# Cross-attention of a perceiver layer: from one head pair at a time with queries on the partitions to groups of four head pairs with keys on the partitions

## The chip, the cores and the metric

The kernel runs on one core of a Trainium2 chip. The metric is the device time of one execution in microseconds; less is better. Times in this document are microseconds unless marked ns. The engines are called by the names of the profile: PE is TensorE (matmuls), PEld its weight loads, DVE is VectorE, ACT is ScalarE, POOL is GpSimd, SP is SyncE, which only issues DMAs here.

## The reference

```python
# x (8, 64, 256), ctx (8, 1601, 256); 16 heads of 64
x = x + xattn(layernorm(x), ctx, ctx)     # the part that is changed
x = x + attn(layernorm(x))                # softmax over the queries' axis, 64 tokens
x = x + ffn(layernorm(x))                 # silu(gate) * up, int weights / 127

def xattn(Q, K, V):
    q = (Q @ WQ).reshape(N, ql, 16, 64); k = (K @ WK)...; v = (V @ WV)...
    compat = einsum('nqhk,nlhk->nhql', q, k) / sqrt(64)
    weights = softmax(compat, axis=3)                     # over the 1601 keys
    attn = einsum('nhqk,nkhv->nqhv', weights, v).reshape(N, ql, 1024)
    return attn @ WO + bO
```

## The kernel before, in words

Neither kernel makes k or v. The scores of a head are (q WK^T) ctx^T, so q is first multiplied by the head's WK^T (`q_by_wk`), and the result `qp` is multiplied by the transposed context `ctxT`. In the same way the probabilities are multiplied by the context itself (`ctxs`), and only the small result by WV (`by_wv`). Two heads of 64 queries make one tile of 128 rows, a pair; 8 pairs by 8 batches are G = 64 steps.

Products that need precision are made of three f32r matmuls: each operand is split into a high part (ACT copies it to f32r) and a low part (DVE subtracts the high part from the original), and high by high, high by low and low by high are summed. Products written as plain f32 run as several passes; the profile shows each as two MATMUL records.

One step t of batch b, queries on the partitions:

- the scores of the next step, four PSUM banks of 400 or 402 keys (`scores_chunk`, six matmuls each, with `qp` as weights and `ctxT` as what streams, line 1047 of the profile);
- row maximum by DVE over free elements (`max_first`, `max_last`, L721, L726, L728), exponential by ACT straight from PSUM with the row's bias and the row sum for nothing (`exps`, L467, L469), `rowsum` and `rinv` on columns of one element (`sums`, L733, L736);
- the probabilities of this step, 128 queries by 1601 keys, are transposed by PE in 13 blocks (`probs_transposes`, L1032), in a ring of two PSUM banks; ACT and DVE split each bank into `probsT` (`t_hi` L457, `t_lo` L707);
- the second product: per block of 128 keys one matmul of 512 columns (probsT high by both parts of `ctxs`, L1140) and one of 256 (probsT low by ctxs high, L1142);
- `o_finish` and `o_scale_lo` normalise, `o_transposes` (L1055) turns the result, `by_wv` (L1062) multiplies by WV, `heads_low` and `heads_high` store.

POOL splits the context of the batch after next (`split`, L352 and L357: one copy and one subtraction of 128 x 3072 and one each of 65 x 256), when the second products of a batch are done. SP reloads `raw` once per batch. In steps 6 and 7 of a batch the context of the next batch is transposed between other work (`ctx_transposes`, L1022). Each engine's order is written out by hand; engines meet only by semaphores, and an engine that waits holds back all that is behind the wait in its own order.

The stages after cross-attention (output projection, self-attention, feed forward) keep their instructions, apart from where the weight transposes and the split of the heads stand.

Of the kernel before, what the change touches and what calls it, by code (L numbers as in the profile page):

```python
# [12 lines left out]
P = 128  # L13
# [4 lines left out]
def perceiver_layer(nc, x, ctx, WQ, WK, WV, WO, bO, q_w, q_b, k_w, k_b, v_w, v_b, l_w, l_b,  # L18
# [5 lines left out]

# [11 lines left out]
    G = NB * NT  # L36
# [3 lines left out]
    NC = 4  # L40
    CW = (SL - 1) // NC
    CL = (NC - 1) * CW
    SLP = NC * CW + 2
# [3 lines left out]
    assert NC * CW + 1 == SL and CW % 2 == 0 and SQ == DH and 0 < JR < P and NT == 8  # L47

    GROUPS = [(0, 4), (4, 8), (8, 12), (12, NJ)]
    CTG = [(0, 2), (2, 4), (4, 6), (6, 8), (8, 10), (10, 11), (11, 12), (12, NJ)]  # L50
    NG, NCT = len(GROUPS), len(CTG)
    RING = NT * NG + NCT
    CT_STEP = NT - 2
    CT_AT = (0, 1, 5, 8, 11)
    CT_EARLY = len(CT_AT)
    CT_NEED = [next(i for i, c in enumerate(CTG) if c[1] * P >= min((n + 1) * CW + 2 * (n == NC - 1), JF * P + 1)) + 1
               for n in range(NC)]

# [3 lines left out]
    def sb(name, shape, dt=F32, at=None):  # L62
# [4 lines left out]
        if at is None:  # L67
# [4 lines left out]
    ident = sb("ident", [P, P])  # L72
    xs = sb("xs", [P, NI, D])
# [18 lines left out]
    xn_at = place[0]  # L92
    xn = sb("xn", [P, NI, D])
    xnT = sb("xnT", [P, 2, KD, TOK], F32R)
    heads_at = place[0]
    headsT = sb("headsT", [P, NT, TOK])
    WQs = sb("WQs", [P, KD, HD], at=heads_at)
    WKs = sb("WKs", [P, KD, HD], at=heads_at + 4 * KD * HD)
    WVs = sb("WVs", [P, KD, HD])
    WVs_end = place[0]  # L100
    wo_at = place[0]
    WKT = sb("WKT", [P, NT, D])
    WOs = sb("WOs", [P, NT, D], at=wo_at)
    qbd_at = place[0]
    qbd = sb("qbd", [P, NT, NB, P])
    work_at = place[0]
    ctxT = sb("ctxT", [P, 2, KD, SLP], F32R)
    probs = sb("probs", [P, 2, SL])
    probsT = sb("probsT", [P, 2, NJ, P], F32R)
    qp = sb("qp", [P, 2, KD, P], F32R)  # L110
    o_lo = sb("o_lo", [P, D])
    o_sb = sb("o_sb", [P, D])
    oT = sb("oT", [P, KD, P])
    raw_at = place[0]
    raw = sb("raw", [P, NJ, D])
    ctxs_at = place[0]
    ctxs = sb("ctxs", [P, 2, NJ, 2, D], F32R)
# [4 lines left out]
    s1_at = ctxs_at + 4 * NJ * 2 * D  # L122
    WQp = sb("WQp", [P, 2, KD, HD], F32R, at=s1_at)


    nat = [sb("nat0", [P, NT, D], at=xn_at), sb("nat1", [P, NT, D], at=raw_at), sb("nat2", [P, NT, D], at=raw_at + W4),
           sb("nat3", [P, KD, HD], at=wo_at)]
    WOp = sb("WOp", [P, 2, NT, D], F32R, at=raw_at + 2 * W4)
    wp = [sb(f"wp{n}", [P, 2, KD, HD] if n < 3 else [P, 2, NT, D], F32R,
             at=(qbd_at if n < 2 else work_at) + (n % 2) * 2 * W4) for n in range(4)]  # L130
    headsP = [sb("headsP0", [P, NT, TOK], F32R, at=work_at + 4 * W4),
              sb("headsP1", [P, NT, TOK], F32R, at=raw_at + 4 * W4)]
# [3 lines left out]
    fp = [sb("fp0", [P, 2, KD, HID], F32R, at=work_at + 4 * W4),  # L136
          sb("fp1", [P, 2, KD, HID], F32R, at=work_at + 4 * W4 + 2 * F4),
          sb("fp2", [P, 2, NM, D], F32R, at=work_at)]
    q2_at = (work_at + 4 * W4 + 4 * F4 + 31) // 32 * 32
# [3 lines left out]
    att = sb("att", [P, 2, 2 * NT, SQ], at=wo_at)  # L143
    heads2 = sb("heads2", [P, 2, NT, TOK], F32R, at=qbd_at)
# [3 lines left out]
    assert WVs_end - heads_at >= 3 * F4 + 4 * HD and q2_at >= raw_at and q2_at + 8 * W4 <= s1_at + 4 * NJ * 2 * D  # L148
    assert raw_at + 4 * W4 <= s1_at and gate_at + 24 * HT <= q2_at + 8 * W4
# [8 lines left out]
    with ExitStack() as es:  # L158
        ps = es.enter_context(nc.psum_tensor("ps", [P, 8, 512], F32))
        SC, TP, ACC, MISC = 0, 4, 6, 7  # L160
        QB = [SC, SC + 1, SC + 2, SC + 3, SC, SC + 1, ACC, TP + 1]
        XT = [TP, SC, SC]
# [5 lines left out]
        def sem(name):  # L168
# [7 lines left out]
        ident_zeroed, ident_ready, pads_zeroed, qbd_zeroed, q2_zeroed = (  # L176
            sem("ident_zeroed"), sem("ident_ready"), sem("pads_zeroed"), sem("qbd_zeroed"), sem("q2_zeroed"))
# [9 lines left out]
        ring_filled, ring_hi, ring_freed = sem("ring_filled"), sem("ring_hi"), sem("ring_freed")  # L187
        scores_filled, row_max, neg_max, exp_done, sum_done, rinv_ready = (
            sem("scores_filled"), sem("row_max"), sem("neg_max"), sem("exp_done"), sem("sum_done"), sem("rinv_ready"))
        av_filled, olo_ready, o_ready = sem("av_filled"), sem("olo_ready"), sem("o_ready")  # L190
        ot_filled, ot_copied, vp_filled, vp_low, vp_high = (
            sem("ot_filled"), sem("ot_copied"), sem("vp_filled"), sem("vp_low"), sem("vp_high"))
        qp_filled, qp_hi, qp_ready = sem("qp_filled"), sem("qp_hi"), sem("qp_ready")
        ctx_hi, ctx_lo, ctx_ready = sem("ctx_hi"), sem("ctx_lo"), sem("ctx_ready")
# [51 lines left out]
        def ct_base(b):  # L246

            return 0 if isinstance(b, int) and b == 0 else b * RING - NG

        def t_base(b, t, last):  # L250

            return NCT + b * RING + t * NG + (NCT if t > CT_STEP and not last else 0)

        def ring_bank(n):

            return TP + n % 2
# [6 lines left out]
        def wt_bank(n):  # L263
            return n if n < 4 else 4 + n % 4

        def batches(eng, step):

            for t in range(NT):
                step(0, t, True, False)
            with eng.Fori(1, NB - 1) as b:  # L270
                for t in range(NT):
                    step(b, t, False, False)
            for t in range(NT):
                step(NB - 1, t, False, True)
# [3 lines left out]
        def _(sp):  # L278
# [14 lines left out]
            sp.wait_ge(ring_filled, NCT)  # L293
            sp.wait_ge(ctx_ready, 1)
            load_raw(1)
            with sp.Fori(2, NB) as b:
                sp.wait_ge(ring_filled, ct_base(b - 1) + NCT)
                sp.wait_ge(ctx_ready, b)
                load_raw(b)

            sp.wait_ge(ring_filled, ct_base(NB - 1) + NCT)
            sp.wait_ge(ctx_ready, NB)
            sp.wait_ge(av_filled, NT * (NB - 1))
# [4 lines left out]
            sp.wait_ge(qp_filled, G)  # L308
            sp.dma_start(WOs[:], WO.rearrange("(t p) n -> p t n", p=P)).then_inc(wo_loaded, 16)

            sp.wait_ge(vp_filled, G)
# [3 lines left out]
            sp.wait_ge(wo_ready, 1)  # L315
            sp.dma_start(nat[3][:], l_w.rearrange("(k p) n -> p k n", p=P)).then_inc(nat3_loaded, 16)
# [9 lines left out]
        def _(pool):  # L326
            pool.memset(ident[:], 0.0).then_inc(ident_zeroed, 1)
            pool.wait_ge(ident_zeroed, 1)
            pool.affine_select(out=ident[:], in_=ident[:], compare_op=ALU.not_equal, fill=1.0, base=0,
                               pattern=[[-1, P]], channel_multiplier=1).then_inc(ident_ready, 1)  # L330
            pool.memset(ctxT[:, :, :, SL:SLP].bitcast(F32), 0.0).then_inc(pads_zeroed, 1)
            for half in range(2):
                lo, hi = half * DH, half * DH + DH

# [6 lines left out]
            def split(b):  # L341
# [7 lines left out]
                for n, (j0, j1, rows) in enumerate(parts):  # L349
                    if n:  # L350
                        pool.wait_ge(ctx_hi, 2 * b + 1)
# [1033 lines left out]
```

## Time and profile before

| what | value |
|---|---|
| median of 3 runs | 917.06 us (916.78 to 918.88) |
| the profiled execution | 918.22 us, span of its instructions 916.0 us |
| mean granted TensorE clock | 0.998 of full speed |
| busy: PE, DVE, ACT, POOL | 889.8, 522.4, 441.4, 126.6 us |

Busy is time in which an engine had an instruction of its own under way; matmuls overlap, so the mean duration of one is longer than the distance to the next. The distance is read from the chain of work that ended last, which gives the share of each matmul, or from a window of the timeline.

### The profile page before, as it was taken

The numbers are of one execution on the slowest core, as the hardware profiler recorded it, in microseconds if no ns is written. First come the engines' busy times: TensorE is split into PE (matmuls) and PEld (weight loads), VectorE is DVE, ScalarE is ACT, GpSimd is POOL, SyncE is SP. The second block draws the span as 40 slices with busy tenths as digits, with TensorE's granted clock in tenths as the row PEclk, the third lists the DMA queues.
The fourth block names the chain that finished last, engine by engine and source line by source line (L and its number), as shares of the span: only waits on it lengthen the run. The fifth ranks groups of instructions, "written<-read, shape, count | busy, mean of one in ns | idle before, by whom it ended". The sixth has DMA issues, their size and how long they took to land.

```text
span 916.0 us, 16004 instructions
## 1 busy us (share of the span) xinstructions
PE 889.8 (97%) x5978; PEld 832.3 (91%) x5978; DVE 522.4 (57%) x1068; ACT 441.4 (48%) x999; POOL 126.6 (14%) x51
## 2 busy tenths in 40 slices
PE   6999999999999999999999999999999999999878
PEld 5899999999999999999999999999999998888778
DVE  6655555555555555565556555555555555678875
ACT  5544544444444544454445444554454444555542
POOL 6600030002200130004000400040000002370000
PEclk9999999999999999999999999999999999999999
DMA  7200010002000100010001000010004001040000
GB/s 244 74 1 1 1 72 1 1 1 73 0 0 0 72 0 0 0 72 0 0 0 68 3 0 0 10 61 0 0 0 138 1 1 47 21 154 1 2 1 24
DMA packets 14193, 26.17 MB, mean 29 GB/s; under 512 B 2760, under 2 KB 12240, under 8 KB 13136
## 3 DMA queue, kind: packets, MB, share of 16 engines
q1 hardware_dynamic: 11504, 25.18, 7.9%
q10 hardware_dynamic: 2656, 0.53, 0.3%
q8 instruction: 23, 0.38, 0.2%
q14 instruction: 10, 0.08, 0.0%
HBM read 25.18 MB, written 0.52 MB: 28 GB/s over the span
## 4 chain that ended last, share of the span: by engine, by line
PE 91%; DVE 6%; ACT 2%; issue 1%; DMA 0%; ACTq 0%; DVEq 0%
PE ps L1047 31%; PE ps L1140 21%; PE ps L1142 11%; PE ps L1032 10%; PE ps L967 6%; PE ps L1038 3%; PE ps L1062 3%; PE ps L1022 2%; PE ps L1055 2%; DVE heads L882 1%; PE ps L1342 1%; DVE xn L658 1%; DVE fp L814 1%; DMA xs<-in_x_dram 0%; PE ps L1161 0%
## 5 line engine op out<-in xcount | busy, mean ns | idle before, releaser
L1047 PE MATMUL ps<-ctxT,qp 128*128 128x400 f32 (+1 forms) x1536 | 333.9, 358 | 0.2
L1140 PE MATMUL ps<-ctxs,probsT 128*128 (+2 forms) x832 | 309.5, 409 | 0.0
L1047 PEld LDWEIGHTS ps<-ctxT,qp 128*128 128x128 f32 x1536 | 264.1, 189 | 4.8 <-DVE ctxT L700 1.9
L1142 PE MATMUL ps<-ctxs,probsT 128*128 (+2 forms) x832 | 231.9, 279 | 0.0
L707 DVE TENSOR_TENSOR probsT<-ps,probsT 128x512 fp32r<-128x512 f32 (+1 forms) x256 | 150.2, 587 | 126.5 <-ACT probsT L457 125.4
L1140 PEld LDWEIGHTS ps<-ctxs,probsT 128*128 128x128 f32 (+1 forms) x832 | 156.6, 188 | 29.2
L457 ACT ACTIVATE probsT<-ps 128x512 fp32r<-128x512 f32 (+1 forms) x256 | 131.9, 516 | 86.9 <-PE ps L1032 86.0
L1142 PEld LDWEIGHTS ps<-ctxs,probsT 128*128 128x128 f32 (+1 forms) x832 | 157.4, 189 | 0.0
L1032 PE MATMUL ps<-ident,probs 128*128 128x128 f32 (+1 forms) x832 | 132.8, 273 | 2.1 <-issue 1.2
L1032 PEld LDWEIGHTS ps<-ident,probs 128*128 128x128 f32 (+1 forms) x832 | 102.1, 140 | 11.9 <-issue 1.8
L467 ACT ACTIVATE probs<-ps,negmax 128x1200 f32<-128x1200 f32 x64 | 80.8, 1262 | 61.2 <-DVE negmax L728 61.2
L352 POOL CAST ctxs<-raw 128x3072 f32 (+3 forms) x16 | 25.2, 1575 | 516.6 <-PE ps L1142 501.3
L721 DVE TENSOR_REDUCE rowmax<-ps 128x1 f32<-128x1200 f32 x64 | 89.5, 1398 | 2.2 <-PE ps L1047 2.2
L733 DVE TENSOR_TENSOR rowsum<-expsum 128x1 f32<-128x1 f32 x64 | 15.7, 245 | 112.7 <-ACT probs L469 112.6
L741 DVE SCALAR_TENSOR_TENSOR o_sb<-ps,rinv,o_lo 128x256 f32<-128x256 f32 x64 | 31.0, 484 | 78.9 <-ACT o_lo L476 78.9
L476 ACT ACTIVATE o_lo<-ps,rinv 128x256 f32<-128x256 f32 x64 | 30.4, 475 | 80.2 <-PE ps L1142 79.5
L357 POOL TENSOR_TENSOR ctxs<-raw,ctxs 128x3072 f32 (+3 forms) x16 | 60.3, 3771 | 2.5 <-POOL ctxs L352 1.1
L481 ACT ACTIVATE oT<-ps 128x256 f32<-128x256 f32 x64 | 24.7, 386 | 64.4 <-PE ps L1055 64.4
L700 DVE TENSOR_TENSOR ctxT<-ps,ctxT 128x512 fp32r<-128x512 f32 (+1 forms) x64 | 35.7, 572 | 26.5 <-ACT ctxT L451 26.2
L485 ACT ACTIVATE headsT<-ps 64x64 f32 (+1 forms) x64 | 13.9, 217 | 73.3 <-PE ps L1062 73.3
L451 ACT ACTIVATE ctxT<-ps 128x512 fp32r<-128x512 f32 (+1 forms) x64 | 32.1, 506 | 31.1 <-PE ps L1022 30.3
L1062 PE MATMUL ps<-oT,WVs 128*128 128x128 f32 x256 | 38.9, 274 | 0.4 <-ACT oT L481 0.4
(101 smaller groups left out, 912.7 us busy)
## 6 DMA issues: line engine op xcount, KB each, us to landing
raw<-in_ctx_dram SPq DMA_DIRECT2D x8, 1536.0 KB
WKs<-in_L_xattn_WK_dram SPq DMA_DIRECT2D x4, 256.0 KB, 5.6
WQs<-in_L_xattn_WQ_dram SPq DMA_DIRECT2D x4, 256.0 KB, 6.5
WVs<-in_L_xattn_WV_dram SPq DMA_DIRECT2D x1, 1024.0 KB, 11.9
nat<-in_L_attn_q_w_dram SPq DMA_DIRECT2D x1, 1024.0 KB, 5.6
nat<-in_L_attn_k_w_dram SPq DMA_DIRECT2D x1, 1024.0 KB, 8.2
nat<-in_L_attn_v_w_dram SPq DMA_DIRECT2D x1, 1024.0 KB, 10.5
WOs<-in_L_xattn_WO_dram SPq DMA_DIRECT2D x1, 1024.0 KB, 5.2
```

Source lines behind the costliest of these rows:

```text
L357: pool.tensor_tensor(ctxs[0:rows, b % 2, j0:j1, 1, :], raw[0:rows, j0:j1, :], ctxs[0:rows, b % 2, j0:j1, 0, :].bitcast(F32), ALU.subtract) ...
L457: act.activation(probsT[0:rows, 0, j0:j1, :].rearrange("p j n -> p (j n)"), ps[0:rows, ring_bank(i), 0:(j1 - j0) * P], ACT.Copy).then_inc( ...
L467: act.activation(probs[:, par, 0:CL].rearrange("p (c n) -> p c n", c=NC - 1), ps[:, SC:SC + NC - 1, 0:CW], ACT.Exp, bias=negmax[:, par:par ...
L700: dve.tensor_tensor(ctxT[:, 1, :, j0 * P:j0 * P + w], src, ctxT[:, 0, :, j0 * P:j0 * P + w].bitcast(F32), ALU.subtract).then_inc(ring_free ...
L707: dve.tensor_tensor(probsT[0:rows, 1, j0:j1, :].rearrange("p j n -> p (j n)"), ps[0:rows, ring_bank(i), 0:(j1 - j0) * P], probsT[0:rows, 0 ...
L721: dve.tensor_reduce(rowmax[:, par, 0:1], ps[:, SC:SC + NC - 1, 0:CW], AX.XY, ALU.max)
L967: ins = pe.matmul(out, left(a, k), right(c, k), start=(k == 0 and a + c == 0), stop=(k == n - 1 and a == 1))
L1032: ins = pe.transpose(ps[0:r, ring_bank(i), c:c + P], probs[:, t % 2, j * P:j * P + r], ident[:])
L1047: ins = pe.matmul(ps[:, SC + n, 0:w], qp[:, a, k, :], ctxT[:, c, k, n * CW:n * CW + w], start=(r == 0), stop=(r == len(order) - 1))
L1062: ins = pe.matmul(ps[:, MISC, 0:P], WVs[:, k, t * P:(t + 1) * P], oT[:, k, :], start=(k == 0), stop=(k == KD - 1))
L1140: pe.matmul(ps[:, ACC, :], probsT[0:r, 0, j, :], ctxs[0:r, b % 2, j, :, :].rearrange("p a d -> p (a d)"), start=(j == 0), stop=False)
L1142: ins = pe.matmul(ps[:, ACC, 0:D], probsT[0:r, 1, j, :], ctxs[0:r, b % 2, j, 0, :], start=False, stop=(j == NJ - 1))
```

## The change

The pairs are taken four at a time (TG = 4): NG = 16 groups, two for each batch. Keys lie on the partitions from the start.

- `scores(g, j)` makes, for one block j of 128 keys, the scores of 512 rows (4 pairs) in one PSUM bank: six matmuls of 512 columns with `ctxT` as weights and `qp` as what streams. 13 blocks per group, the last with 65 keys, in a ring of three banks. No probabilities are transposed, and `o_transposes` is gone too.
- ACT copies each bank to SBUF (`keep_scores`, 128 x 512). DVE keeps a running maximum over the blocks (`tile_max`: both inputs in SBUF, 512 elements). PE transposes it (`max_transposes`, 4), DVE reduces it to one maximum per row (`row_max`), PE broadcasts it over the partitions (`max_broadcast`, 4).
- The blocks are then worked in 7 chunks of two (the last of one, 65 rows): DVE subtracts the maximum in place (`shift`, one input in PSUM, 1024 elements), ACT makes the exponential in place (`exps`), ACT copies the high part (`probs_hi`), DVE writes the low part over the values (`probs_lo`, both inputs in SBUF).
- The row sums are no longer a by-product of the exponential: POOL adds the chunks (`sums`: five additions of 1024 elements, one on 65 rows of 512, and a last one of 512), PE sums over the partitions with a matrix of ones (`sum_partitions`, plain f32, 512 columns), DVE inverts 128 x 512 (`invert_sums`).
- `second_product(g, c)`: 12 matmuls of 512 columns for a chunk. `normalize` multiplies 2 x 512 elements from PSUM by `rinv`; `by_wv` takes the group's 8 products at once.
- POOL splits the context in four pieces per batch, in place of whole, into a single buffer, each when the second product has passed that piece (`av_done`), and builds the block diagonal of the queries for each group (`block_diagonal`).
- The loops over batches are unrolled. The buffers are laid out anew; of the tail the order of the first weight transposes, the head splits and a few loads changes.

The order of each engine in one group (this is what the prediction's steps walk through):

```diff
+            # scalar engine
+            def group(g):
+                more, far, turn = g < NG - 1, g < NG - 2, g % 2 == 0 and g < NG - 2
+                for j in range(NJ):
+                    if more:
+                        keep_scores(g + 1, j)
+                    if j in (1, 3, 5, 7):
+                        exps(g, 3 + j // 2)
+                    if j == 3 and g > 0:
+                        heads_low(g - 1)
+                    if j in (8, 9, 10):
+                        probs_hi(g, j - 8)
+                for n in range(NCH):
+                    if turn:
+                        ctx_split_hi(g // 2 + 1, n)
+                    if n < 4:
+                        probs_hi(g, 3 + n)
+                    if far and n in (2, 3):
+                        qp_split_hi(g + 2, n - 2)
+                    if more and n in (2, 3, 4):
+                        exps(g + 1, n - 2)
...
+            # vector engine
+            def group(g):
+                if g > 0:
+                    normalize(g - 1)
+                for j in range(NJ):
+                    if more:
+                        tile_max(g + 1, j)
+                    if j in (1, 3, 5, 7):
+                        shift(g, 3 + j // 2)
+                    if j == 3 and g > 0:
+                        heads_high(g - 1)
+                    if j in (9, 10, 11):
+                        probs_lo(g, j - 9)
+                for n in range(NCH):
+                    if turn:
+                        ctx_split_lo(g // 2 + 1, n)
+                    if more and n == 0:
+                        row_max(g + 1)
+                    if n < 4:
+                        probs_lo(g, 3 + n)
+                    if far and n in (2, 3):
+                        qp_split_lo(g + 2, n - 2)
+                    if more and n in (1, 2, 3):
+                        shift(g + 1, n - 1)
+                    if n == 4:
+                        invert_sums(g)
...
+            # tensor engine
+            def group(g):
+                if more:
+                    for j in range(NJ):
+                        scores(g + 1, j)
+                        if j == 2 and g > 0:
+                            by_wv(g - 1)
+                for c in range(NCH):
+                    second_product(g, c)
+                    if turn:
+                        ctx_transposes(g // 2 + 1, c)
+                    if more and c == 0:
+                        max_transposes(g + 1)
+                    if more and c == 1:
+                        max_broadcast(g + 1)
+                    if far and c in (2, 3):
+                        qp_tiles(g + 2, c - 2)
+                    if c == 5:
+                        sum_partitions(g)
```

And the functions that are new, cut to their waits and their work:

```diff
+            def keep_scores(g, j):
+                n, r = s_fill(g, j), rows_of(j)
+                act.wait_ge(ring_filled, n + 1)
+                act.activation(S[g % 2][0:r, j, :], ps[0:r, ring_bank(n), :], ACT.Copy).then_inc(ring_act, 1)
+            def exps(g, c):
+                act.wait_ge(sub_done, NCH * g + c + 1)
+                act.activation(s_chunk(g, c), s_chunk(g, c), ACT.Exp, scale=SCALE).then_inc(exp_done, 1)
+            def probs_hi(g, c):
+                act.wait_ge(exp_done, NCH * g + c + 1)
...
+                if c >= PHC:
+                    act.wait_ge(av_done, NCH * g + c - PHC + 1)
+                act.activation(ph_chunk(c), s_chunk(g, c), ACT.Copy).then_inc(ph_done, 1)
...
+            def tile_max(g, j):
+                n, r = s_fill(g, j), rows_of(j)
+                dve.wait_ge(ring_act, n + 1)
+                if j == 0:
...
+                    dve.tensor_copy(runmax[:], S[g % 2][:, j, :]).then_inc(ring_dve, 1)
+                else:
+                    dve.wait_ge(ring_dve, n)
+                    dve.tensor_tensor(runmax[0:r, :], S[g % 2][0:r, j, :], runmax[0:r, :], ALU.max
+                                      ).then_inc(ring_dve, 1)
+            def shift(g, c):
...
+                dve.wait_ge(ring_act, s_fill(g, CH[c][1] - 1) + 1)
+                dve.tensor_tensor(s_chunk(g, c), s_chunk(g, c),
+                                  ps[0:r, MB, :].unsqueeze(1).broadcast_to([r, n, RW]), ALU.subtract
+                                  ).then_inc(sub_done, 1)
+            def probs_lo(g, c):
+                dve.wait_ge(ph_done, NCH * g + c + 1)
+                dve.wait_ge(sum_done, NCH * g + max(c, 1))
+                dve.tensor_tensor(pl_chunk(g, c), s_chunk(g, c), ph_chunk(c).bitcast(F32), ALU.subtract
+                                  ).then_inc(lo_done, 1)
+            def invert_sums(g):
+                dve.wait_ge(sum_filled, g + 1)
+                dve.reciprocal(rinv[:], ps[:, X, :]).then_inc(rinv_ready, 1)
...
+            def sums(g):                                  # on POOL
...
+                pool.wait_ge(exp_done, NCH * g + 2)
+                pool.tensor_tensor(psum2[:], s_chunk(g, 0), s_chunk(g, 1), ALU.add).then_inc(sum_done, 1)
+                for c in range(2, NCH):
+                    pool.wait_ge(exp_done, NCH * g + c + 1)
+                    pool.wait_ge(sum_done, NCH * g + c - 1)
+                    into = psum2[0:chunk_rows(c), 0:CH[c][1] - CH[c][0], :]
+                    pool.tensor_tensor(into, into, s_chunk(g, c), ALU.add).then_inc(sum_done, 1)
...
+            for g in range(NG):                           # POOL's order
+                if g < NG - 2:
+                    block_diagonal(g + 2)
+                sums(g)
+                if g % 2 and g < NG - 1:
+                    for k in range(4):
+                        split((g + 1) // 2, k)
...
+            def ring_free(n):                             # on PE, before a bank is filled
+                if n < RING:
+                    pe.wait_ge(wkT_copied, n + 1)
+                elif is_ctx(n - RING):
+                    pe.wait_ge(ring_dve, n - RING + 1)
+                else:
+                    pe.wait_ge(ring_act, n - RING + 1)
+            def max_transposes(g):
+                pe.wait_ge(ring_dve, s_fill(g, NJ - 1) + 1)
...
+            def second_product(g, c):
+                pe.wait_ge(lo_done, NCH * g + c + 1)
+                pe.wait_ge(ctx_ready, 4 * (g // 2) + c // 2 + 1)
```

## Rows read from the trace of the kernel before

**Rows 1.** The page: busy time, share of the span and instructions by engine.
```profile
PE 889.8 (97%) x5978; PEld 832.3 (91%) x5978; DVE 522.4 (57%) x1068; ACT 441.4 (48%) x999; POOL 126.6 (14%) x51
```

**Rows 2.** Chain that ended last by line; window 215 to 310 (PE, PEld, DVE, ACT, POOL).
```profile
PE ps L1047 31%; PE ps L1140 21%; PE ps L1142 11%; PE ps L1032 10%; PE ps L967 6%; PE ps L1038 3%; PE ps L1062 3%; PE ps L1022 2%; PE ps L1055 2%; DVE heads L882 1%; PE ps L1342 1%; DVE xn L658 1%; DVE fp L814 1%; DMA xs<-in_x_dram 0%; PE ps L1161 0%
...
215.00:310.00 95.00, 94.97 (x612) 88.95 (x613) 50.97 (x105) 45.49 (x105) 10.70 (x4) 1.00 0.05 18
```

**Rows 3.** Timeline, POOL: first instruction of two successive context splits (start, duration).
```profile
223.04 2.76 POOL L352 CAST ctxs<-raw 128x3072 f32 x1 [83.56 <-PE ps L1142]
...
317.77 2.75 POOL L352 CAST ctxs<-raw 128x3072 f32 x1 [83.52 <-PE ps L1142]
```

**Rows 4.** Pieces of the chain in order of time: start, length, what.
```profile
29.62 2.80 PE ps L967 x12
...
126.08 0.23 PE ps L1140
...
127.85 0.44 PE ps L1032 x4
128.28 1.10 PE ps L1047 x6
```

**Rows 5.** Groups by line and shape (busy, mean ns); last, two queued ACT copies (timeline).
```profile
L457 ACT ACTIVATE probsT<-ps 128x512 fp32r<-128x512 f32 x192 | 114.5, 597 | 67.9 <-PE ps L1032 67.0
L580 ACT ACTIVATE att<-att 128x1024 f32<-128x1024 f32 x4 | 4.2, 1062 | 10.7 <-DVE att L865 10.7
L687 DVE TENSOR_TENSOR WQp<-WQs,WQp 128x512 fp32r<-128x512 f32 x4 | 2.6, 686 | 0.7 <-ACT WQp L421 0.7
L865 DVE TENSOR_TENSOR att<-ps,colmax 128x1024 f32<-128x1024 f32 x4 | 4.9, 1224 | 0.1
L874 DVE TENSOR_TENSOR att<-att,colinv 128x1024 f32<-128x1024 f32 x4 | 4.9, 1225 | 0.1
L1062 PE MATMUL ps<-oT,WVs 128*128 128x128 f32 x256 | 38.9, 274 | 0.4 <-ACT oT L481 0.4
...
20.12 1.06 ACT L451 ACTIVATE ctxT<-ps 128x512 fp32r<-128x512 f32 x2
```

**Rows 6.** Groups by line and shape: POOL's additions, and DVE's reciprocals of two sizes.
```profile
L379 POOL TENSOR_TENSOR headsP<-headsT,headsP 128x1024 fp32r<-128x1024 f32 x3 | 7.2, 2403 | 16.9 <-ACT headsP L547 16.9
...
L736 DVE RECIPROCAL rinv<-rowsum 128x1 f32<-128x1 f32 x64 | 10.5, 164 | 2.2
L872 DVE RECIPROCAL colinv<-colsum 128x16 f32<-128x16 f32 x4 | 1.0, 253 | 0.1
```

**Rows 7.** L733's durations (min/median/max ns), then timeline of DVE and POOL at two places.
```profile
L733 DVE TENSOR_TENSOR rowsum<-expsum x64: 158/159/2216, 33.2 to 774.9; 128x1 f32<-128x1 f32 x64
...
131.75 6.82 POOL L357 TENSOR_TENSOR ctxs<-raw,ctxs 128x3072 f32 x1 [0.18 <-POOL ctxs L352]
137.82 0.77 DVE L733 TENSOR_TENSOR rowsum<-expsum 128x1 f32<-128x1 f32 x1 [2.00 <-ACT probs L469]
...
793.41 4.74 POOL L379 TENSOR_TENSOR headsP<-headsT,headsP 128x1024 fp32r<-128x1024 f32 x2 [3.04 <-ACT headsP L547]
793.65 2.27 DVE L658 TENSOR_SCALAR xn<-xs,meanvar,rstd 128x256 f32<-128x256 f32 x1
795.84 1.28 DVE L814 TENSOR_TENSOR wp<-ps,wp 128x512 fp32r<-128x512 f32 x2
```

**Rows 8.** Timeline, PE; then by window: length, PE busy, granted clock, DMA.
```profile
796.99 3.08 PE L967 MATMUL ps<-WOp,headsP 128*128 128x256 f32 x24
881.45 4.57 PE L967 MATMUL ps<-wp,heads 128*128 128x256 f32 x24 [2.63 <-DVE heads L882]
...
881.40:883.00 1.60, 1.55 (x7) 0.50 0.00 0
...
885.00:886.00 1.00, 1.00 (x11) 1.00 0.00 0
```

**Rows 9.** Timeline at the end of cross-attention: the last second product.
```profile
784.08 0.28 PE L1142 MATMUL ps<-ctxs,probsT 65*128 65x256 f32 x1
```

More of the change, by code:

```diff
@@ L39, in perceiver_layer @@
     NJ = JF + 1
[L40 to L43, printed above, removed]
+    CH = [(j, min(j + 2, NJ)) for j in range(0, NJ, 2)]
+    NCH = len(CH)
+    PHC = 3
+    SLP = SL + SL % 2
     HID = w_gate.shape[0]
@@ L46, in perceiver_layer, with rows_of @@
     SCALE = float(DH) ** -0.5
[L47 to L57, printed above, removed]
+    RING = 3
+    assert SQ == DH and 0 < JR < P and NT == 8 and RW == 512 and NCH == 7 and NB % 2 == 0
+    def rows_of(j):
+        return P if j < JF else JR
     place = [SBUF_START]
@@ L72, in perceiver_layer @@
     ident = sb("ident", [P, P])
+    ones = sb("ones", [P, P])
     xs = sb("xs", [P, NI, D])
@@ L263, in wt_bank @@
         def wt_bank(n):
[L264 to L274, printed above, removed]
+            return n if n < 3 else 5 if n == 3 else 4 + n % 4
         @block.sync
@@ L489, in _ @@
+            for t in range(4):
                 q_copy(t)
[L490 to L536 removed]
@@ L540, in wt_split_hi @@
+            for g in range(NG):
+                group(g)
             def wt_split_hi(n):
@@ L808, in _ @@
-            batches(dve, step)
-            o_finish(G - 1, (NT - 1) % 2)
+            for i in range(NCH):
+                ctx_split_lo(0, i)
+                if i < 4:
+                    q_copy(i + 4)
+            for k in range(KD):
+                qp_split_lo(0, k)
+            for j in range(NJ):
+                tile_max(0, j)
+            row_max(0)
+            for k in range(KD):
+                qp_split_lo(1, k)
+            for c in range(3):
+                shift(0, c)
+            def group(g):
+                more, far, turn = g < NG - 1, g < NG - 2, g % 2 == 0 and g < NG - 2
+                if g > 0:
+                    normalize(g - 1)
+                for j in range(NJ):
+                    if more:
+                        tile_max(g + 1, j)
[18 more added lines that the diff above has]
+                        invert_sums(g)
@@ L812, in wt_split_lo @@
+            for g in range(NG):
+                group(g)
             def wt_split_lo(n):
@@ L1154, in _ @@
-            batches(pe, step)
+                if i < 4:
+                    project_q(i + 4)
+            for k in range(KD):
+                qp_tiles(0, k)
+            for j in range(NJ):
+                scores(0, j)
+            max_transposes(0)
+            qp_tiles(1, 0)
+            max_broadcast(0)
+            qp_tiles(1, 1)
+            pe.wait_ge(wv_loaded, 16)
+            pe.wait_ge(ones_ready, 1)
+            def group(g):
+                more, far, turn = g < NG - 1, g < NG - 2, g % 2 == 0 and g < NG - 2
+                if more:
+                    for j in range(NJ):
+                        scores(g + 1, j)
[13 more added lines that the diff above has]
+                        sum_partitions(g)
@@ L1156, in weight_transposes @@
+            for g in range(NG - 1):
+                group(g)
             def weight_transposes(n, pieces):
+                if n == 5:
+                    pe.wait_ge(wt_ready, 4)
                 if n >= 8:
```

740 lines of the change are left out of this document (297 added, 443 removed).

## The prediction

> **What bounds the kernel now.** First the page: PE is busy 97% of the span, DVE 57%, ACT 48%, POOL 14% [rows 1]. Then the chain that ended last: scores 31%, second product 21 + 11%, transposes of probabilities 10%; and a window of the steady state, in which PE is idle for 0.03 us of 95 [rows 2]. So cross-attention is bound by PE's own work. A batch takes 317.77 - 223.04 = 94.7 us [rows 3], four steps 47.4. The chain's pieces give the distances [rows 4]: twelve matmuls of 512 columns 2.80 (0.233 each), six of 400 columns 1.10, four transposes 0.44 (0.11 each), five pairs of the second product 127.85 - 126.08 = 1.77 (0.354 each).
>
> **PE's work for four pairs.** Removed: 52 + 8 transposes at 0.11, 6.6 us. Scores: 78 x 0.233 = 18.2 for 16 x 1.10 = 17.6, +0.6. Second product: 18.2 for 52 x 0.354 = 18.4, -0.2. New: 8 transposes for the maximum, 0.9. `sum_partitions` has no row: at least one pass of 512 columns (0.23); a plain f32 product of 128 columns is two records (256 for 128 products, [rows 5]), each with the mean duration of a transpose's, so 0.22, and four times that is 0.9, which I take. Sum 47.4 - 6.6 + 0.6 - 0.2 + 0.9 + 0.9 = 43.0 us. If PE stayed the bound, 16 groups would save some 70 us. The `by_wv` and q by WK products are only moved.
>
> **The order between two scores.** In the score phase of `group(g)` (13 blocks of 1.4 us, 20 us with `by_wv` 1.8) ACT's order is two `keep_scores`, one `exps`, and again. `exps` waits for `shift`; `shift` stands on DVE behind `tile_max` of the same j; that waits for the copy just made. So two blocks are one serial round. Durations [rows 5]: copy of 512 from PSUM 0.60 (two queued ones 1.06 together), `exps` 1.06, `tile_max` 0.69 (nearest row: two SBUF inputs, 512), `shift` 1.22. From the end of one `exps`, hops at 0.04: second copy ends at 1.04, first `tile_max` at 1.24, second at 1.96, `shift` 3.10 (its start overlaps by 0.08), next `exps` 4.2. PE needs 2.8 for the same two blocks. Behind ACT's wait stand the copies that free PE's ring of three banks; the ring covers only the first round.
>
> **What DVE and POOL exclude, the largest term.** `rowsum`, one element from two SBUF inputs, takes 0.16 us; while POOL runs a subtraction it takes 0.77 and ends 0.02 after POOL does (131.75 + 6.82 = 138.57), once 2.22. L658, SBUF to SBUF, takes 2.27 beside POOL's first addition; L814, which reads PSUM, runs at 0.64 each beside the second one [rows 7]. So such a DVE operation waits for POOL's whole instruction. The change has POOL add 1024 elements, 2.40 us [rows 6], after each `exps`: just when two `tile_max` with two SBUF inputs are due. POOL is ready 0.05 after `exps`, `tile_max` only at 0.55, behind a copy, so POOL comes first. Round: POOL lets go at 2.25 (the rows suggest 0.2 before its recorded end), `tile_max` 2.94 and 3.66, `shift` 4.80, `exps` 5.9; I take 6.0. Bounds: 4.2 (sizes like these don't exclude each other) and 6.6 (no overlap at all). I stay near the upper one because the rows show the wait twice for twice. The Trainium skill (SBUF — State Buffer, on its two separate sides) says that a DVE operation with two SBUF inputs and a GpSimd operation that reads SBUF hold the shared ports as an exclusive lock for the whole instruction; by it the round would be the same 6.0, and it speaks against this change.
>
> **The reciprocal.** 128 x 16 takes 0.253 and 128 x 1 0.164 [rows 6], 6 ns for each further element: 512 take 3.2 us. Lower bound 0.7, the pace of a plain operation. It starts 1.2 before the group's end, and `normalize` (2 x 0.69) and the first `tile_max` stand behind it. The Trainium skill (VectorE: DVE Perf Modes, walkthrough of the pipeline) has the divide repeated 8 times; at its 0.96 GHz I estimate 4.3 us, +1 us a group.
>
> **A group from its start.** Odd group: reciprocal to 2.0, two context splits left over 3.3, `normalize` 4.6, two `tile_max` 5.9, `shift` 7.1, `exps` 3 at 8.1. Rounds of 6.0: `exps` 4 at 14.1, 5 at 20.1; the last chunk is short (65 rows of 512), 5.0: 25.1. Then an addition of POOL 1.2, `tile_max`, POOL's last addition 1.2, `tile_max`, `probs_lo` 1.22 (a row with two SBUF inputs, [rows 5]): 30.3. There the second product starts; PE's scores, though they wait for copies, end near 28. `max_transposes` waits for the last `tile_max`, which stands behind two more `probs_lo` and two `tile_max` (4.5 in all): 34.8. The rest is PE's alone: six chunks 15.4, 0.9 for the maximum, qp 1.8, sums 0.9: 53.8 us. Even group: no leftover splits (`exps` 3 at 7.1), but POOL comes late from splitting the new context and makes two additions in a row, +2.5; and 2.5 of context transposes at the end: 57.8 us. Two groups 111.6, where a batch had 94.7.
>
> **Sum.** The last q projections ended at 32.4 with 4.4 of scores among them [rows 4]; now 28, with qp 1.8, `scores(0)` 18.2: 48. The maximum, group 1's qp and three `shift` and `exps` stand before ACT's first copy of group 0, so that group counts from 56.6 and, with no `by_wv`, ends at 112.6. Groups 1 to 14: 7 x 111.6 = 781, less 4.7 in group 14, which prepares nothing. Group 15, without scores, waits for POOL's additions and `probs_lo`, 32: 921. The old tail from the last product, 916.0 - 784.3 [rows 9] = 132, and 2 for a reciprocal that now lies open: 1055. Around the span lie 2.2 (918.22 against 916.0); the profiled execution is 1.2 above the median. I round down for overlap I have not counted: **1050 us**.
>
> Costed at nothing: POOL's splits and `block_diagonal` during second products, since the three PH buffers let PE run 5.6 us ahead of `probs_hi` 1.06, `probs_lo` 1.22 and one POOL instruction 2.4; without that cover some 2 us a group. The reload of `raw`: it now has 25 us until its transposes; if late, each turn waits for the rest. The tail's new order of weight transposes, as PE does them in either place.
>
> **Rivals.**
> 1. The clock falls too. After 2.6 us idle PE ran at 0.50 of its clock (1.2 GHz) for over 3 us: 24 matmuls took 4.57 us in place of 3.08 [rows 8]. The walk above has PE idle for some 3 us before `scores` 9, and 1 to 2 before the second product and `max_transposes`. Most of the slow time falls where PE would wait anyway; if it doesn't, +1.5 to 3 us a group: 1085.
> 2. The large operations don't exclude each other. Rounds of 4.2: the same walk gives 47.2 and 48.6 us, and 927 in all, 1% slower. For it: the waits in the rows are of operations of 1 and 256 elements. Against it: POOL's side was the large one each time. Mixed cases lie between 927 and 1000.
> 3. PE stays the bound, the other side: 53.4 + 15 x 43.0 + 24 - 6.5 + 134 = 850. It decides if a round of two blocks is under 2.8, or if the ring smooths the phase: ACT's own work in it is 13 x 0.53 + 3.5 + 3.2 = 13.6 us of 20, so only the order costs. Against it: 0.60 + 0.69 + 1.22 + 1.06, each waiting for the one before, is 3.6 already.
>
> **Numbers.** Forecast 0.62, rival 1 0.18, rival 2 0.13, rival 3 0.07. The range takes in the first two and the mixed cases: 960 to 1100. The forecast's own is 1010 to 1085 (rounds of 5.3 to 6.6). Below 0.3% this kernel's measurement can't tell a difference. Faster 0.08 (rival 3 and a little of rival 2), same 0.02, slower 0.90.
>
> **What the profile after would show.** PE busy 80 to 85%, and DVE, ACT and POOL in the chain that ended last with tens of percent together. `tile_max` with a mean well above 0.69: one of about 2.5 in each round, ending as an addition of POOL ends; `shift` unstretched at 1.22. PE waiting for `keep_scores`, `probs_lo`, and `tile_max` at `max_transposes`. A reciprocal of 3.2, two groups in 112 us. If `tile_max` stays at 0.69, that step is wrong and rival 2 or 3 holds; if score matmuls at a granted 0.5 end the phase, rival 1. The forecast also fails if POOL's additions aren't in step with `exps` as I have them.

## The result: 14% slower, and the profile after

The changed kernel takes 1045.58 us (median of 4 runs, 1045.24 to 1047.09) where the kernel before took 917.97 on the same chip: a ratio of 1.139, 95% interval 1.1364 to 1.1417. The forecast was 1050, range 960 to 1100. It held, and its main terms came out one by one; some smaller errors cancelled, as told further down.

The page of the kernel after, first span and engines, then the chain that ended last by engine and by line. These answer to [rows 1] and [rows 2].

```profile
span 1044.1 us, 11673 instructions
PE 879.8 (84%) x4474; PEld 708.2 (68%) x4474; DVE 767.8 (74%) x836; ACT 449.4 (43%) x703; POOL 392.2 (38%) x226
DVE 39%; PE 39%; issue 10%; ACT 10%; POOL 1%; DMA 0%; DVEq 0%; SPq 0%; ACTq 0%
DVE runmax L712 21%; PE ps L1092 21%; PE ps L965 9%; DVE S L725 6%; ACT S L480 5%; DVE rinv L742 4%; ACT S L476 3%; PE ps L1048 3%; PE ps L1033 2%; DVE heads L880 1%; PE ps L1103 1%; DVE PL L732 1%; PE ps L1069 1%; PE ps L1078 1%; POOL headsP L400 1%
```

PE falls from 97% of the span to 84%. It is busy for 10 us less, and the span is 128 us longer: its idle time has grown from 26 us to 164. The 10 us hide two changes. In the run with both edits (below) the same 4474 matmuls are busy for 825.7 us at a mean granted clock of 0.99; here the clock is 0.948. So the missing transposes save some 64 us of PE's work, and the lower clock gives some 54 of them back. The chain's largest line is no longer PE's. It is `tile_max` (L712) with 21%. POOL, whose additions are the cause, has 1% of the chain: a DVE operation that it holds up is recorded as busy DVE, so the time stands under the victim's name.

Groups by line and shape, kernel after (busy, mean ns of one, idle before with its releaser):

```profile
L712 DVE TENSOR_TENSOR runmax<-S,runmax 128x512 f32<-128x512 f32 x176 | 241.7, 1373 | 104.2 <-ACT S L476 96.4 <-DVE runmax L712 0.5
L725 DVE TENSOR_TENSOR S<-S,ps 128x1024 f32<-128x1024 f32 x96 | 116.1, 1212 | 0.5
L374 POOL TENSOR_TENSOR psum<-psum,S 128x1024 f32<-128x1024 f32 x64 | 154.3, 2410 | 152.4 <-ACT S L480 149.0
L742 DVE RECIPROCAL rinv<-ps 128x512 f32<-128x512 f32 x16 | 53.7, 3358 | 54.8 <-PE ps L1103 54.8
```

The two DVE lines read side by side give the reason. `shift`, which has one operand in PSUM, takes 1.21 for 1024 elements. `tile_max`, with both in SBUF, takes 1.37 in the mean for 512, twice the 0.69 of such an operation alone [rows 5]. The reciprocal takes 3.36, where 3.2 was forecast.

Waits of the kernel after (us in total, times, longest):

```profile
ACT S L480 <- DVE S L725: 235.2, 71, 8.5
PE ps L965 <- ACT S L476: 103.1, 51, 3.7
PE ps L1069 <- DVE runmax L712: 13.1, 16, 1.4
PE ps L1092 <- DVE PL L732: 10.1, 7, 4.5
```

PE waits above all in its scores (L965) for `keep_scores` (L476). That copy stands in ACT's queue behind `exps` (L480), which waits for `shift` (L725), and `shift` behind `tile_max`. One such round, from the timeline of the kernel after (start, duration, engine, line; x2 are two instructions in a row), in the odd group whose first score matmul starts at 439.52:

```profile
446.39 1.06 ACT L480 ACTIVATE S<-S 128x1024 f32<-128x1024 f32 x1 [1.89 <-DVE S L725]
...
447.53 2.40 POOL L374 TENSOR_TENSOR psum<-psum,S 128x1024 f32<-128x1024 f32 x1 [4.27 <-ACT S L480]
447.97 3.31 DVE L712 TENSOR_TENSOR runmax<-S,runmax 128x512 f32<-128x512 f32 x2 [1.61 <-ACT S L476]
...
451.20 1.21 DVE L725 TENSOR_TENSOR S<-S,ps 128x1024 f32<-128x1024 f32 x1
...
452.45 1.06 ACT L480 ACTIVATE S<-S 128x1024 f32<-128x1024 f32 x1 [3.39 <-DVE S L725]
453.58 2.38 POOL L374 TENSOR_TENSOR psum<-psum,S 128x1024 f32<-128x1024 f32 x1 [3.65 <-ACT S L480]
```

`exps` ends at 447.45, POOL's addition starts 0.08 later and ends at 449.93. The first `tile_max` is recorded from 447.97 to 450.50, in place of 0.69 us; less its own 0.69, it was let go at 449.81, 0.12 before POOL's recorded end. The second runs from 450.59 to 451.28. Then `shift`, then the next `exps`, 6.06 us after the last (forecast: 6.0). PE needs 2.8 for the same two blocks.

### The profile page after: what moved, and what is told of

It reads as the page before. It is cut to its first block, busy times and chain, and to the rows that moved or that the text cites. A ratio compares the mean times of both kernels' runs of the same rounds, so it can differ in the third digit from the quotient of the medians.

```text
span 1044.1 us, 11673 instructions
## 1 busy us (share of the span) xinstructions
PE 879.8 (84%) x4474; PEld 708.2 (68%) x4474; DVE 767.8 (74%) x836; ACT 449.4 (43%) x703; POOL 392.2 (38%) x226
## 4 chain that ended last, share of the span: by engine, by line
DVE 39%; PE 39%; issue 10%; ACT 10%; POOL 1%; DMA 0%; DVEq 0%; SPq 0%; ACTq 0%
DVE runmax L712 21%; PE ps L1092 21%; PE ps L965 9%; DVE S L725 6%; ACT S L480 5%; DVE rinv L742 4%; ACT S L476 3%; PE ps L1048 3%; PE ps L1033 2%; DVE heads L880 1%; PE ps L1103 1%; DVE PL L732 1%; PE ps L1069 1%; PE ps L1078 1%; POOL headsP L400 1%
## 5 line engine op out<-in xcount | busy, mean ns | idle before, releaser
L965 PE MATMUL ps<-qp,ctxT 128*128 128x512 f32 (+1 forms) x1248 | 346.5, 434 | 114.5 <-ACT S L476 103.1
L965 PEld LDWEIGHTS ps<-qp,ctxT 128*128 128x128 f32 (+1 forms) x1248 | 245.8, 203 | 203.8 <-ACT S L476 127.8
L712 DVE TENSOR_TENSOR runmax<-S,runmax 128x512 f32<-128x512 f32 x192 | 252.6, 1315 | 104.9 <-ACT S L476 97.1
L1092 PE MATMUL ps<-PH,ctxs 128*128 128x512 f32 (+1 forms) x832 | 272.8, 409 | 10.1 <-DVE PL L732 10.1
L374 POOL TENSOR_TENSOR psum<-psum,S 128x1024 f32<-128x1024 f32 (+1 forms) x80 | 175.4, 2193 | 192.8 <-ACT S L480 189.2
L480 ACT ACTIVATE S<-S 128x1024 f32<-128x1024 f32 (+1 forms) x112 | 111.4, 995 | 235.5 <-DVE S L725 235.2
L1092 PEld LDWEIGHTS ps<-PH,ctxs 128*128 128x128 f32 (+1 forms) x832 | 152.4, 190 | 50.1 <-DVE PL L732 14.7
L1092 PE MATMUL ps<-PL,ctxs 128*128 128x512 f32 (+1 forms) x416 | 163.9, 394 | 0.0
L732 DVE TENSOR_TENSOR PL<-S,PH 128x1024 fp32r<-128x1024 f32 (+1 forms) x112 | 137.4, 1230 | 33.5 <-ACT PH L488 32.8
L476 ACT ACTIVATE S<-ps 128x512 f32<-128x512 f32 (+1 forms) x208 | 117.5, 587 | 86.6 <-PE ps L965 86.6
L725 DVE TENSOR_TENSOR S<-S,ps 128x1024 f32<-128x1024 f32 (+1 forms) x112 | 126.8, 1135 | 0.5
```

Of the source, the lines that this page charges most:

```text
L374: pool.tensor_tensor(into, into, s_chunk(g, c), ALU.add).then_inc(sum_done, 1)
L476: act.activation(S[g % 2][0:r, j, :], ps[0:r, ring_bank(n), :], ACT.Copy).then_inc(ring_act, 1)
L480: act.activation(s_chunk(g, c), s_chunk(g, c), ACT.Exp, scale=SCALE).then_inc(exp_done, 1)
L712: dve.tensor_tensor(runmax[0:r, :], S[g % 2][0:r, j, :], runmax[0:r, :], ALU.max).then_inc(ring_dve, 1)
L725: dve.tensor_tensor(s_chunk(g, c), s_chunk(g, c), ps[0:r, MB, :].unsqueeze(1).broadcast_to([r, n, RW]), ALU.subtract).then_inc(sub_done, 1)
L732: dve.tensor_tensor(pl_chunk(g, c), s_chunk(g, c), ph_chunk(c).bitcast(F32), ALU.subtract).then_inc(lo_done, 1)
```

## The experiments

All were timed in three rounds against the kernel before. Unless it says otherwise, a kernel is the changed one with the one edit. First the two suspected causes, each by itself, and the reciprocal.

**Short additions on POOL.**

```diff
-                    into = psum2[0:chunk_rows(c), 0:CH[c][1] - CH[c][0], :]
-                    pool.tensor_tensor(into, into, s_chunk(g, c), ALU.add).then_inc(sum_done, 1)
+                    into = psum2[0:chunk_rows(c), 0:CH[c][1] - CH[c][0], 0:16]
+                    pool.tensor_tensor(into, into, s_chunk(g, c)[:, :, 0:16], ALU.add).then_inc(sum_done, 1)
```

> POOL's additions of chunks 2 to 6 are cut to 16 of 512 columns, so the row sums are incomplete; all waits and their order stay. If a tile_max waits for POOL's whole addition (the forecast's step), it falls from a mean of 1.37 to 0.69 us, a round of two score blocks from 6.1 to 4.2 us, and the kernel to 925 to 945 us. If the order of ACT alone makes the rounds, or if DVE's two SBUF inputs are slow for another reason, the round stays near 6 and the time near 1045.

Measured: 954.75 us, ratio 1.041 (1.039 to 1.043), 91 us less than the changed kernel. Of POOL's five additions of each group the whole ones fell to 0.28 us and the short one to 0.22, the `tile_max` of 512 by 128 from 1.37 to 0.86. The first addition of each group, the last one and the context splits are still whole. So the additions are indeed what costs; the time lies 10 us above the expected 925 to 945. But the edit takes two things away, a reader of SBUF and POOL's work, and the next one parts them.

**The maximum read from PSUM.** `tile_max` reads the scores where PE wrote them, in place of ACT's copy. It still waits for that copy, so it comes when it did before, and POOL does all its work. PE's ring is freed by `tile_max`, which is later.

```diff
-                    dve.tensor_copy(runmax[:], S[g % 2][:, j, :]).then_inc(ring_dve, 1)
+                    dve.tensor_copy(runmax[:], ps[:, ring_bank(n), :]).then_inc(ring_dve, 1)
...
-                    dve.tensor_tensor(runmax[0:r, :], S[g % 2][0:r, j, :], runmax[0:r, :], ALU.max
+                    dve.tensor_tensor(runmax[0:r, :], ps[0:r, ring_bank(n), :], runmax[0:r, :], ALU.max
...
-                    pe.wait_ge(ring_act, n - RING + 1)
+                    pe.wait_ge(ring_dve, n - RING + 1)
```

> tile_max reads the block from PSUM in place of ACT's copy in SBUF (still after the copy), and the bank comes free after it; POOL's additions stay whole. If the exclusion needs two SBUF inputs on DVE, tile_max is 0.69 at all times and the kernel is at 925 to 950 us, much as with short additions; if POOL's traffic slows any DVE work that touches SBUF, it stays at 1020 to 1050. A ring bank is held 0.7 us longer; if that binds, it costs up to 1 us a round, 60 us in all.

Measured: 938.09 us, ratio 1.0212 (1.019 to 1.0234), 107 us less. Groups by line and shape, then the timeline of one round, maximum from PSUM:

```profile
L712 DVE TENSOR_TENSOR runmax<-ps,runmax 128x512 f32<-128x512 f32 x176 | 121.3, 689 | 117.4 <-ACT S L476 112.3 <-DVE runmax L712 0.5
L374 POOL TENSOR_TENSOR psum<-psum,S 128x1024 f32<-128x1024 f32 x64 | 152.6, 2384 | 86.9 <-ACT S L480 83.0 <-POOL psum L374 0.4
```

```profile
398.18 1.06 ACT L480 ACTIVATE S<-S 128x1024 f32<-128x1024 f32 x1 [1.88 <-DVE S L725]
399.31 2.41 POOL L374 TENSOR_TENSOR psum<-psum,S 128x1024 f32<-128x1024 f32 x1 [4.26 <-ACT S L480]
399.75 0.69 DVE L712 TENSOR_TENSOR runmax<-ps,runmax 128x512 f32<-128x512 f32 x1 [1.61 <-ACT S L476]
400.88 0.69 DVE L712 TENSOR_TENSOR runmax<-ps,runmax 128x512 f32<-128x512 f32 x1 [0.43 <-ACT S L476]
401.49 1.21 DVE L725 TENSOR_TENSOR S<-S,ps 128x1024 f32<-128x1024 f32 x1
402.73 1.06 ACT L480 ACTIVATE S<-S 128x1024 f32<-128x1024 f32 x1 [1.89 <-DVE S L725]
```

POOL's addition lasts as long as before, and two `tile_max` run inside it at 0.69. Of these operations only the place of one operand has changed. The round is 4.55 (forecast without exclusion: 4.2), and the kernel is still 2% slower than before: what is left is the order between two scores.

**A write without a read on POOL.** The same five additions become a `memset` of the same tile.

```diff
-                    pool.tensor_tensor(into, into, s_chunk(g, c), ALU.add).then_inc(sum_done, 1)
+                    pool.memset(into.bitcast(mybir.dt.bfloat16), 1.0).then_inc(sum_done, 1)
```

> The changed kernel with POOL's additions of chunks 2 to 6 replaced by memsets of the same place as 2048 halves (about 1.8 us), which write and don't read; the row sums are wrong. If DVE operations with two SBUF inputs are excluded only by a POOL operation that reads SBUF, tile_max has a mean of about 0.86 as with short additions, and the time is 945 to 960. If any POOL operation excludes them, tile_max waits up to 1.3 us in each round, mean above 1.0, and the time is 980 to 1010.

Measured: 953.33 us, ratio 1.0368 (1.0347 to 1.0389). Groups by line and shape, then the timeline, memset on POOL:

```profile
L712 DVE TENSOR_TENSOR runmax<-S,runmax 128x512 f32<-128x512 f32 x176 | 138.5, 787 | 119.0 <-ACT S L476 113.9 <-DVE runmax L712 0.5
L374 POOL MEMSET psum<- 128x2048 bf16 x64 | 115.8, 1809 | 128.1 <-ACT S L480 126.0
```

```profile
406.48 1.81 POOL L374 MEMSET psum<- 128x2048 bf16 x1 [4.84 <-ACT S L480]
406.94 0.69 DVE L712 TENSOR_TENSOR runmax<-S,runmax 128x512 f32<-128x512 f32 x1 [1.61 <-ACT S L476]
408.06 0.69 DVE L712 TENSOR_TENSOR runmax<-S,runmax 128x512 f32<-128x512 f32 x1 [0.42 <-ACT S L476]
```

Here `tile_max` has two operands in SBUF and still runs at 0.69 inside a POOL instruction of 1.8 us. So it waits for a POOL operation that reads SBUF, and not for one that only writes it. The Trainium skill (SBUF — State Buffer, section on its two separate sides) says just this, that a DVE operation with two SBUF inputs is locked out "only against a GpSimd op that reads SBUF"; this case's runs agree, with 1.37 against 0.79 in the mean. The kernel before has a row that is not of this kind: L658, one input, took 1.93 beside a memset of POOL (at 806.01 in its trace; at 799.02, with POOL idle, it took 0.41). No run here tells why.

**`exps` later in ACT's order.** The copies that free PE's ring go ahead of the `exps` that waits.

```diff
-                    if j in (1, 3, 5, 7):
-                        exps(g, 3 + j // 2)
+                    if j in (3, 5, 7, 8):
+                        exps(g, {3: 3, 5: 4, 7: 5, 8: 6}[j])
```

> ACT does each exps of the score phase one pair of blocks later (after blocks 3, 5, 7 and 8), so that it no longer waits for the shift just issued; nothing else is changed. If order and exclusion both matter, as forecast, the rounds shorten but tile_max, shift and the part of POOL's addition that excludes tile_max still fill DVE: about 3.8 to 4.5 us a round, 940 to 985 us. If the order is all, PE is the bound again and the time is 850 to 890. If the exclusion is all, it stays at 1030 to 1045.

Measured: 983.13 us, ratio 1.0715 (1.0697 to 1.0733), 62 us less. Waits (us in total, times, longest), `exps` later:

```profile
PE ps L1092 <- DVE PL L732: 38.9, 17, 6.1
PE ps L965 <- ACT S L476: 30.6, 27, 2.3
```

`tile_max` is as slow as ever (1.32), but PE's scores wait 31 us in place of 103. Part of the gain is lost again at the second product, which now waits 39 us for `probs_lo`, in place of 10, since the `exps` before it come later.

**A copy in place of the reciprocal.**

```diff
-                dve.reciprocal(rinv[:], ps[:, X, :]).then_inc(rinv_ready, 1)
+                dve.tensor_copy(rinv[:], ps[:, X, :]).then_inc(rinv_ready, 1)
```

> The reciprocal of 128 x 512 becomes a copy of the same size (so the heads are multiplied by the sums, not divided): 0.69 in place of 3.36 us. The forecast has it ahead of normalize and the first tile_max of each group, so 1 to 2.7 us a group come back: 1005 to 1030 us. If it is hidden behind the wait for the second product's end or for ACT's copies, the time stays within 5 us of 1045.

Measured: 1030.02 us, ratio 1.1229 (1.1209 to 1.1249), 15.6 less. The instruction fell from 3.36 to 0.69, but a group did not get 2.7 us back. From one group's first score matmul to the next one's, odd groups take 51.9 in place of 52.75 and even ones 55.75 in place of 56.15. Groups 1 to 13 give 8.4 of the 16.5 us between the two spans; the rest lies in the last two groups and the tail, less 2 lost ahead of group 1. The trace shows what takes the reciprocal's place. In odd groups it is the copy at j = 0, from SBUF to SBUF. It now comes while POOL makes an addition and takes 1.78 in place of 0.42; its mean was 0.65 before. Groups by line and shape, copy in place of the reciprocal:

```profile
L709 DVE COPY runmax<-S 128x512 f32<-128x512 f32 x16 | 23.3, 1459 | 11.8 <-ACT S L476 11.8
```

In even groups the first `exps` comes 2.4 us earlier, and the next two `tile_max` then stand beside two additions of POOL in a row (5.40 us for both).

**Both edits (maximum from PSUM, `exps` later).**

> tile_max reads PSUM and ACT's exps come one pair of blocks later. If exclusion and order are the two causes of the score phase's waits and nothing else is, the phase runs at PE's pace: each group loses the 1.7 us a round that were left, 5 us a group less than with the PSUM maximum alone, 850 to 880 us and faster than the kernel before. If DVE's own work (about 20.7 us in a phase of 20) or the ring of three banks, now held through the maximum, takes over, it ends at 880 to 920.

Measured: 895.35 us, ratio 0.9739 (0.9718 to 0.9761): faster than before. PE is busy 93%. That is more than the 850 to 880 expected if these two causes were all. Each edit is worth less with the other in place: alone 107 and 62, on top of the other 88 and 43, together 150. PE's largest wait that is left is `max_transposes`: 21.6 us for the last `tile_max`, which stands behind `probs_lo` 1 and 2, as the prediction's walk has it. So what is left over is a third place in DVE's order, and not, as the expectation had it, DVE's total work or the ring.

**`probs_lo` 1 and 2 behind the last `tile_max`,** on top of both edits.

```diff
-                    if j in (9, 10, 11):
-                        probs_lo(g, j - 9)
+                    if j == 9:
+                        probs_lo(g, 0)
+                for c in (1, 2):
+                    probs_lo(g, c)
```

> As e5_both, and probs_lo 1 and 2 are issued after the last tile_max, which max_transposes waits for. If that wait is left as forecast (1 to 1.5 us a group), 15 to 20 us less than e5_both; if the second product then waits for probs_lo 1 instead, no gain.

Measured: 872.66 us, ratio 0.9479 (0.945 to 0.9507), 22.7 less, a little more than expected; the wait at `max_transposes` is gone from the list.

**Row sums to 4 columns,** on top of that: four matmuls of 4 columns add up the partitions, the reciprocal takes 128 by 4 elements, and four transposes and a copy on ACT spread it.

```diff
-                dve.reciprocal(rinv[:], ps[:, X, :]).then_inc(rinv_ready, 1)
+                dve.reciprocal(rrow[:], ps[:, X, 0:4 * TG].rearrange("p (t n) -> p t n", n=4)[:, :, 0]).then_inc(rrow_ready, 1)
...
-                pe.matmul(ps[:, X, :], ones[:], psum2[:, 0, :], start=True, stop=True).then_inc(sum_filled, 1)
+                for i in range(TG):
+                    ins = pe.matmul(ps[:, X, 4 * i:4 * i + 4], psum2[:, 0, i * P:(i + 1) * P], ones[:, 0:4],
+                                    start=True, stop=True)
```

> As e6_lo_after, and the row sums are brought to four columns by PE, inverted there (128 x 4), and broadcast like the maximum, with ACT's copy to SBUF, one chunk earlier. The reciprocal of 3.36 us goes, and with it the wait of scores 1 for the last context split: 1 to 2 us a group, 15 to 30 us less than e6_lo_after. If the reciprocal is hidden once the rest is mended, within 5 us of it.

Measured: 868.98 us, ratio 0.9445 (0.9423 to 0.9466), the lowest median of all. The gain of 3.7 is far from the expected 15 to 30: a miss, and hardly clear of the noise, since the intervals of the two ratios overlap. The reciprocal is down to 0.18 us. Odd groups are 0.8 shorter (41.93 against 42.75), as the wait for the last context split is gone, but even ones are 0.45 longer (44.4 against 43.95). The page of this kernel, then PE's row of a score phase from its timeline:

```profile
PE 827.9 (95%) x4634; PEld 700.3 (81%) x4634; DVE 613.5 (71%) x836; ACT 459.7 (53%) x719; POOL 402.1 (46%) x226
PE 87%; DVE 9%; ACT 2%; issue 1%; DMA 1%; SPq 0%; ACTq 0%; DVEq 0%
```

```profile
407.19 14.10 PE L972 MATMUL ps<-qp,ctxT 128*128 128x512 f32 x60
```

Sixty score matmuls, ten blocks, run in 14.1 us without a gap: 1.4 a block, PE's own pace, at which rival 3 reckoned (850 us).

**Each cause put back into this fastest kernel.** First `tile_max` and the copy at j = 0 read SBUF again, and PE's ring waits for ACT as in the changed kernel:

```diff
-                    dve.tensor_tensor(runmax[0:r, :], ps[0:r, ring_bank(n), :], runmax[0:r, :], ALU.max
+                    dve.tensor_tensor(runmax[0:r, :], S[g % 2][0:r, j, :], runmax[0:r, :], ALU.max
```

> e7_row_sums with one step taken back: tile_max reads ACT's copy in SBUF again, two SBUF inputs beside POOL's whole additions. From e3_exps_later to e5_both this step was worth 88 us. If the exclusion costs as much when all else is mended, 945 to 965; if the reciprocal and the order of probs_lo made most of it, 890 to 920.

Measured: 967.76 us, ratio 1.0546 (1.0528 to 1.0563), 99 us more. Then, with the maximum from PSUM again, `exps` in its old place:

```diff
-                    if j in (3, 5, 7, 8):
-                        exps(g, {3: 3, 5: 4, 7: 5, 8: 6}[j])
+                    if j in (1, 3, 5, 7):
+                        exps(g, 3 + j // 2)
```

> e7_row_sums with the other step taken back: ACT's exps stand right behind the copies of blocks 1, 3, 5 and 7 again. From e2_max_from_psum to e5_both this was worth 43 us. If the round of 4.2 to 4.5 us against PE's 2.8 is a cause of its own, 900 to 920 again; if it only matters together with a DVE made late by the reciprocal, within 10 us of 869.

Measured: 922.67 us, ratio 1.0037 (1.0023 to 1.0051), 54 us more. So from either end the exclusion is worth some 100 us (107 and 99) and the order 54 to 62. Both times lie a few us above the ranges that were expected for a cause of its own (945 to 965 and 900 to 920).

## Why the prediction was right

**PE's work.** Forecast 43.0 us a group for 47.4. That is the mean of a group that prepares the next context (2.5 of transposes) and one that doesn't, so 44.3 for the first kind; in the fastest kernel such a group took 44.4 (401.33 to 445.73) and the other kind 41.9 (forecast 41.75). The fastest kernel's 869 against rival 3's 850 shows that PE could have become the bound, as that rival said, and that the orders of ACT and DVE and the exclusion kept it from that.

**The round.** Its terms came out one by one. POOL was ready 0.08 after `exps` and came first, as forecast. It let go 0.12 us before its recorded end, not 0.2. That is half of the difference between 5.9 and the measured 6.06; the rest is POOL's later start and 0.09 between two `tile_max`, where 0.03 was reckoned. In the next round, 6.14, `shift` also starts only as `tile_max` ends. Without the exclusion the round is 4.5, not 4.2: the second `tile_max` waits 0.4 for its copy, and that copy 0.5 for PE's scores. Rival 2's 927 us became 938.

**The walk through a group.** Odd group, counted from its first score matmul at 439.52, forecast / trace: `exps` 3 ends at 8.1 / 7.9, `exps` 4 at 14.1 / 14.0, 5 at 20.1 / 20.1, 6 at 25.1 / 25.2; second product starts at 30.3 / 30.2; `max_transposes` 34.8 / 34.1; end 53.8 / 52.7. The even group after it: 57.8 / 56.2. Two groups, from window totals of the kernel after (length, then busy us of PE, PEld, DVE, ACT, POOL; granted clock; DMA share; GB/s):

```profile
329.11:438.36 109.25, 91.95 (x424) 72.12 (x423) 80.95 (x76) 45.96 (x67) 44.70 (x27) 0.95 0.04 16
```

109.25 for a forecast of 111.6. Up to the second product the walk of the odd group is right within 0.2 us, the reciprocal included. What it has too long is the part behind: in the odd group 0.7 at `max_transposes`, where DVE's short operations overlap by some 0.07 each, and 0.3 after it; in the even group 0.5 before the second product and 1.1 behind it. The run without the reciprocal does not contradict that: an operation can lie on the path with its whole length, and be worth less when it goes, because the next one takes its place.

**What cancelled.** Forecast / trace: scores of group 0 end 48 / 48.5, ACT's first copy of group 0 56.6 / 58.7, group 1 begins 112.6 / 112.4. Groups 1 to 13 took 706.5 for 723.4, 17 less. From there to the last second product it took 90.2 for 85.1, 5 more, and the tail 135 for 134. So the sum of 1055 was 11 us above the span of 1044, and rounding it down to 1050 for overlap that was not counted, a guess, took off half of that. The number is a little better than the sum.

**Rival 1, the clock.** It came true in its mechanism and not in its price. PE, by windows in the phase that follows the round above (length, PE busy, granted clock, DMA share, GB/s):

```profile
463.30:465.20 1.90, 0.00 (x0) 1.00 0.00 0
465.20:467.00 1.80, 1.75 (x4) 0.53 0.00 0
467.00:469.70 2.70, 2.70 (x9) 0.68 0.00 0
```

After idle stretches of 2.8 us and 2.0 with 3.0 of matmuls between them, the granted clock is 0.53, close to the lower of its two levels (1.2 of 2.4 GHz). Twelve score matmuls took 4.61 us in place of 3.04. They ended as the second product began, at 469.70. But that also needs `probs_lo` 0, which ended at 469.45, so of the 1.6 us at most 0.25 showed, as the forecast supposed ("most of the slow time falls where PE would wait anyway"). In the last group the second product itself ran slow for some 5 us. Over the whole kernel the lower clock stretches PE's work by some 54 us, as reckoned above from PE's busy time. How many of them lie among the 128, and how many in time in which PE would have waited anyway, no run shows. What gives the clock back is mending the order and the exclusion: 0.989 with the maximum from PSUM alone, 0.992 in the fastest kernel.

**Costed at nothing.** The context splits cost PE nothing (no wait of PE's names POOL in cross-attention), but they are not undisturbed: the first subtraction of one took 3.42 us in place of 2.40 beside DVE's `probs_lo`, which has two SBUF inputs. The exclusion works in both directions.

**What it said would show.** PE 84% (80 to 85); `tile_max` stretched to 2.5, though it ended 0.57 after POOL's addition and not with it; `shift` at 1.21; PE's three waits as named. One reading was careless: the prediction put POOL beside DVE and ACT in the chain. They have 39 + 10 + 1%, and POOL's part stands under `tile_max`.

## What to carry to other kernels

Count what a saved operation leaves behind: here 4.4 us of PE work a group were saved, and the work that replaced it made two blocks of scores a serial round of four operations, copy, maximum, shift, exponential, longer than PE's own time for them. In a queue of fixed order, put what frees the bound engine's buffers ahead of what waits. And before work goes to POOL, look at which DVE operations with two SBUF operands are due at the same moment; reading one of the operands from PSUM was worth some 100 us here, without a single instruction more or less.

## What the runs showed of the hardware beyond that

- A reciprocal on DVE has its own price for each element: 128 by 512 from PSUM took 3.36 us, a copy of the same tile 0.69. The estimate of 4.3 us, which the prediction worked out from the Trainium skill (VectorE: DVE Perf Modes, walkthrough of the pipeline), is too much by the measurement.
- A POOL addition that excludes DVE takes no longer itself (2.41 against 2.38 with no exclusion) when it came first; the one that comes second alone pays, and is recorded as busy.
- A wait does not give the price of its cause. PE waits 103 us for `keep_scores` in the changed kernel. With both edits the span is 152 us shorter: 98 of them are PE's idle time, and 54 are matmuls that are faster at the higher clock.
